# Feature rows of a finished superblock: computed by GpSimd, or by VectorE and ScalarE

## Chip, cores and metric

One core of a Trainium2 chip. The metric is the device time of one execution in microseconds (us). GpSimd is POOL in the profile, VectorE is DVE, ScalarE is ACT, TensorE is PE (its weight loads PEld), SyncE is SP.

## The reference, cut to what matters

```
x = x + gnn(layernorm(x), h0, a, temp, adj)        # x 4096x128, adj 4096x4096 of 0 and 1
x = x + ffn(layernorm(x), ...)                     # 8 experts, the 2 best used

gnn(x):
    e   = leaky_relu(x @ a[:F] + (x @ a[F:]).T, 0.2)
    U   = softmax(where(adj > 0, e, -9e15), axis=1)
    rowsum = sum(U * 0.5 U, axis=1);  coe = sigmoid(temp)
    feat = coe2 * (0.5 U@x - x*rowsum) + (1 - coe2) * (x + 0.5 U@x - x*rowsum)
    feat = sign(feat) * max(|feat| - 1e-6, 0)
    pu   = U @ feat                                # the second propagation
    ...                                            # a blend of pu, feat, h0, rowsum
```

So the 4096x4096 attention matrix is applied twice: in the first propagation to the rows x, in the second to the rows feat. The change lies in how feat is made from the first product.

## The kernel before, in words

**Attention without exponentials.** Because e is a leaky ReLU of a row term plus a column term, every softmax weight is a product of a row factor and a column factor, from one of two pairs (positive or negative branch). The kernel multiplies two masks by `v` (the rows x times the column factors, kept as a high and a low half in f16) and scales the two results by row factors afterwards. A mask tile is 128 source rows by 512 destination rows in `ring[:, 0]` (positive, made by ACT) or `ring[:, 1]` (negative, made by DVE).

**Loops.** The 4096 destination rows are 8 superblocks of 512 (`s`, 4 tiles of 128 each, `SB = 4`). In the first propagation each superblock runs over 32 source tiles as 4 steps (`b`, `step`) of 4 pairs (`p`) of two tiles. I number the 16 pairs of a superblock 0 to 15, so pair 4 is the first pair of step 1.

**Work of a pair.** PE transposes the comparison results of the pair two ahead into a bank of PSUM (`turn`, L998), DVE turns a transposed tile into a code of a byte in `edges` (`codes`, L670, two per pair), from which ACT makes the positive mask (`positive_masks`, L459) and DVE the negative one (`negative_masks`, L681), both two per pair; then PE multiplies masks by `v` (`sums`, L1014) and by small square factors (L1018) into the four accumulator banks. Twice a step ACT and DVE share the comparison of a loaded chunk of adj with zero (`edge_signs`, L451 and L602).

**Order and its bounds.** Each engine runs its own program in the order in which the code is written; semaphores couple them. PE runs `turn` of pair p+2 only after `code_done` of pair p, and the sums of pair p only after both masks of each tile (`pos_ready`, `neg_ready`). DVE makes the codes of pair p+1 before the negative masks of pair p, except after the last pair of a step, where the masks of both p-1 and p come in a row. The ring holds four tiles, two pairs; `ring_free` frees a slot when PE has used it.

**A finished superblock.** After the first pairs of the next superblock, in `step(s, 0, prev)`: ACT copies the accumulators' positive halves into `t1` with the row factor (`evacuate`, L470); DVE reduces the square sums (`read_squares`, L698) and adds the negative halves (`combine`, L690) after the codes of pair 1; that raises `combined`. POOL waits for it in `finish_rows`: `softmax_sums` (L342 to L353, with a reciprocal by DVE, `invert_sums`, in pair 2), `row_scales` (L358 to L377, all on 4 to 16 elements of a partition, then four operations at L381 that scale and shift the rows x in `xs`), and `features` (L387 to L400, seven operations on 128x512 f32). `feat_ready` lets SP store `xs` to `feat_dram`; `rows_done` frees `t1`, `loc` and the square sums for the next superblock. SP loads the rows x into `xs` (`rows`) a superblock ahead, and issues the chunks of adj (`next_chunks`) as ACT and DVE free them.

**The last superblock** is finished inside `propagate(0, None, None)`, the first superblock of the second propagation. There the 16 pairs have no codes, but ACT and DVE split the stored rows feat into `v` (`high_parts` L482, `low_parts` L653 and L659); pairs 6 to 9 also hold `weight_bounds` (L755). The rows of the last superblock itself are needed only at pair 14. The second propagation then goes on with seven more superblocks, with the expert layer of finished superblocks woven in.

Of the kernel before, what the change touches and what calls it, by code (L numbers as in the profile page):

```python
# [26 lines left out]
P = 128  # L27
N = 4096
F = 128
T = N // P  # L30
SB = 4
W = SB * P
S = T // SB
# [22 lines left out]
def program(nc, x, adj, h0, a, temp, gamma, beta, Wr, br, W1, b1, W2, b2, out):  # L56
    with ExitStack() as ctx:
# [3 lines left out]
        def sem(name):  # L61
            return ctx.enter_context(nc.semaphore(name))
# [97 lines left out]
        evac_done, acc_free = sem("evac_done"), sem("acc_free")  # L160
        xs_in, feat_ready, feat_out = sem("xs_in"), sem("feat_ready"), sem("feat_out")
        sums_ready, inverse_ready = sem("sums_ready"), sem("inverse_ready")
        combined, rows_done = sem("combined"), sem("rows_done")
        f_in = [sem(f"f_in{k}") for k in range(3)]
        v2_done, weights_in = sem("v2_done"), sem("weights_in")
# [120 lines left out]
        def _(pool):  # L286
# [69 lines left out]
            def row_scales(s):  # L356
                sl = ds(s * SB, SB)
                nc.gpsimd.tensor_tensor(cc[:, sl, 0], loc[:, 9], wts[:, sl, 0], ALU.mult)  # L358
                nc.gpsimd.tensor_tensor(cc[:, sl, 1], loc[:, 9], wts[:, sl, 2], ALU.mult)
                nc.gpsimd.tensor_copy(cc[:, sl, 2], loc[:, 6])  # L360

                nc.gpsimd.tensor_scalar(loc[:, 11], loc[:, 10], 0.5 / QS, None, ALU.mult)
                pool.drain()
                nc.gpsimd.tensor_tensor(loc[:, 11], loc[:, 11], loc[:, 8], ALU.mult)
                pool.drain()
                nc.gpsimd.tensor_tensor(rs[:, sl], loc[:, 13], loc[:, 11], ALU.add)
                nc.gpsimd.tensor_tensor(loc[:, 12], loc[:, 13], loc[:, 11], ALU.add)
                pool.drain()

                nc.gpsimd.tensor_scalar(loc[:, 13], loc[:, 12], -1.0, coe[:, 7:8], ALU.mult, ALU.add)  # L370
                pool.drain()
                nc.gpsimd.tensor_tensor(loc[:, 14], loc[:, 13], rstd[:, sl], ALU.mult)
                pool.drain()
                pool.wait_ge(xs_in, s * 16 + 16)
                nc.gpsimd.tensor_tensor(loc[:, 15], mean[:, sl], loc[:, 14], ALU.mult)
                pool.drain()
                nc.gpsimd.tensor_scalar(loc[:, 15], loc[:, 15], -1.0, None, ALU.mult)  # L377
                pool.drain()

                for t in range(SB):  # L380
                    nc.gpsimd.tensor_scalar(xs[:, t, :], xs[:, t, :], loc[:, 14, t:t + 1],  # L381
                                            loc[:, 15, t:t + 1], ALU.mult, ALU.add)

            def features(s):

                pu, mu = t1[:, :, 0:F], t1[:, :, F:2 * F]
                nc.gpsimd.tensor_tensor(pu, pu, mu, ALU.add)  # L387
                pool.drain()
                nc.gpsimd.tensor_tensor(pu, pu, loc[:, 9].unsqueeze(2).to_broadcast([P, SB, F]), ALU.mult)

                nc.gpsimd.tensor_tensor(mu, colmean[:].unsqueeze(1).to_broadcast([P, SB, F]),
                                        loc[:, 6].unsqueeze(2).to_broadcast([P, SB, F]), ALU.mult)
                pool.drain()
                nc.gpsimd.tensor_tensor(xs[:], xs[:], pu, ALU.add)
                pool.drain()
                nc.gpsimd.tensor_tensor(xs[:], xs[:], mu, ALU.add)
                pool.drain()
                nc.gpsimd.tensor_scalar(t1[:, :, 0:F], xs[:], -THRESH, THRESH, ALU.max, ALU.min)
                pool.drain()
                nc.gpsimd.tensor_tensor(xs[:], xs[:], t1[:, :, 0:F], ALU.subtract).then_inc(feat_ready, 1)  # L400
                pool.drain().then_inc(rows_done, 1)

            def finish_rows(s):
                pool.wait_ge(combined, s + 1)
                softmax_sums(s)
                row_scales(s)
                features(s)

            with pool.Fori(0, S, 1) as s:
                finish_rows(s)  # L410
# [21 lines left out]
        def _(act):  # L432
# [31 lines left out]
            def evacuate(s, pairs, weights):  # L464
# [4 lines left out]
                for t in range(SB):  # L469
                    nc.scalar.activation(t1[:, t, :], acc[t][:, 0:2 * F], ACT.Copy,  # L470
                                         scale=weights(s, t)).then_inc(evac_done, 1)

            def row_weight(s, t):
                return wts[:, ds(s * SB + t, 1), 0]

# [10 lines left out]
            def step(s, b, prev=None, first=False, last=False):  # L486
                n = s * B + b
                edge_signs(1, n * 16 + 16)
                for p in range(BP):
                    if p == BP // 2 and not last:  # L490
                        edge_signs(0, n * 16 + 32)
                    if first:
                        high_parts(xn, b * JB + 2 * p, QUARTERS[0:3])
                    positive_masks(s, b * JB + 2 * p, n * BP + p, p)
                    if prev is not None and p == 0:
                        evacuate(prev, s * PAIRS, row_weight)

            def superblock(s, first=False, last=False):
                step(s, 0, None if first else s - 1, first=first)
# [26 lines left out]
            def propagate(s, front, tail):  # L526


                for p in range(PAIRS):
# [9 lines left out]
                        positive_masks(s, 2 * p, (s + S) * PAIRS + p, p, coded=True)  # L539
                    if p == 0 and front is None and tail is None:  # L540
                        evacuate(S - 1, S * PAIRS, row_weight)
                    if front is None:
                        continue
                    if p == 0:
# [17 lines left out]
        def _(dve):  # L562
# [138 lines left out]
            def invert_sums(s):  # L701
                dve.wait_ge(sums_ready, s + 1)
                nc.vector.reciprocal(loc[:, 8], loc[:, 7]).then_inc(inverse_ready, 1)

            def row_weight(s, t):
                return wts[:, ds(s * SB + t, 1), 2]

# [3 lines left out]
            def step(s, b, prev=None, first=False, last=False):  # L711
                n = s * B + b
                for p in range(BP):
                    if p == 0:
                        edge_signs(1, n * 16 + 16)
                    if p == BP // 2 and not last:
                        edge_signs(0, n * 16 + 32)
                    codes(s, b, n, p)
                    if first:
                        low_parts(xn, b * JB + 2 * p, b * BP + p + 1, (),  # L720
                                  QUARTERS[0:3]).then_inc(v_done, 1)
                    if p:
                        negative_masks(s, b * JB + 2 * (p - 1), n * BP + (p - 1), p - 1)
                    if prev is not None and p == 1:
                        read_squares(s)
                        combine(prev, prev * SB, row_weight).then_inc(combined, 1)
                    if prev is not None and p == 2:
                        invert_sums(prev)
                negative_masks(s, b * JB + 2 * (BP - 1), n * BP + (BP - 1), BP - 1)

            def superblock(s, first=False, last=False):
                dve.wait_ge(thr_in, s * 16 + 16)
# [172 lines left out]
            def propagate(s, front, tail):  # L905


                for p in range(PAIRS):
                    if front is None and tail is None:
# [3 lines left out]
                                  QUARTERS[0:HI_ACT[p]]).then_inc(v2_done, 1)  # L913
                        if p == 2:
                            invert_sums(S - 1)
                        if p >= 6 and p < 10:
                            weight_bounds(p - 6)
                        if p == 10:
# [260 lines left out]
```

## Time and profile before

| | |
|---|---|
| median of 3 runs | 924.86 us (924.35 to 924.95) |
| the profiled execution, its span | 924.2 us |
| PE matmul busy | 835.7 us, 90% |
| DVE busy | 731.0 us, 79% |
| ACT busy | 664.6 us, 72% |
| POOL busy | 197.9 us, 21% |

No other time is given for the profiled execution than its span; it stands 0.7 us below the median. The first propagation lies between about 60 and 425 us of the span, the second behind it. In a row of a timeline the first number is the start in us from the span's start, the second the duration of the whole group of instructions; "x4" is their count, and in brackets stands how long the engine was idle before and what ended the wait. Matmuls overlap one another, so the spacing of starts, not a duration, gives their rate.

### The profile page before, as it was taken

What the parts mean: (1) busy time and instruction counts of PE and PEld (TensorE: products, weight loads), DVE (VectorE), ACT (ScalarE), POOL (GpSimd) and SP (SyncE); (2) the same over time, 40 slices, a digit from 0 to 9 for tenths busy, and PEclk for the clock granted to TensorE, in tenths of its full rate; (3) what the DMA queues carried; (4) which work ended last, traced back from release to release, by engine and by line L of the source; (5) the groups of instructions that cost most, each with busy time, mean ns of one, the idle gap of its engine ahead of it and who ended that gap; (6) DMA issues with size and microseconds to landing.
All of it is one profiled execution on the core that took longest, in us unless ns stands there. A gap on an engine that the chain in (4) does not pass through costs nothing.

```text
span 924.2 us, 27523 instructions
## 1 busy us (share of the span) xinstructions
PE 835.7 (90%) x8931; PEld 715.0 (77%) x8931; DVE 731.0 (79%) x1942; ACT 664.6 (72%) x921; POOL 197.9 (21%) x339
## 2 busy tenths in 40 slices
PE   1658899999999999998698999999999999999978
PEld 1647788888888888887576788888888888788846
DVE  7579999999999999998989676685867758577653
ACT  3378878787878787877677668677676877768543
POOL 2086151515151515151610101001010010101000
PEclk9679999999999999999999999999999999999979
DMA  6144566666666666654020101001010010100000
GB/s 183 60 148 139 186 203 199 203 198 201 201 197 203 194 204 193 195 160 127 24 75 6 36 2 46 1 11 34 11 34 0 11 34 11 34 0 24 22 12 12
DMA packets 58214, 88.60 MB, mean 96 GB/s; under 512 B 2712, under 2 KB 21696, under 8 KB 58176
## 3 DMA queue, kind: packets, MB, share of 16 engines
q1 hardware_dynamic: 56048, 81.82, 28.2%
q0 software_dynamic: 2128, 6.31, 2.3%
q8 instruction: 19, 0.31, 0.1%
q14 instruction: 19, 0.16, 0.1%
HBM read 83.91 MB, written 4.21 MB: 95 GB/s over the span
## 4 chain that ended last, share of the span: by engine, by line
PE 73%; DVE 14%; issue 4%; DVEq 3%; ACT 3%; DMA 1%; POOLq 1%; POOL 1%; SPq 0%; ACTq 0%
PE bank L1014 43%; PE bank L1111 12%; PE bank L1099 7%; PE bank L998 5%; DVE ring L681 3%; DVE v L659 2%; DVE edges L670 2%; DVE identb L880 1%; PE bank L987 1%; PE bank L1018 1%; PE bank L1081 1%; ACT ring L459 1%; DMA edges<-in_x 1%; PE bank L980 1%; DVEq L658 1%
## 5 line engine op out<-in xcount | busy, mean ns | idle before, releaser
L1014 PE MATMUL bank<-v,ring 128*128 128x256 f16 (+1 forms) x4096 | 550.2, 273 | 40.3 <-DVE ring L681 20.3
L459 ACT ACTIVATE ring<-edges,kpow 128x512 bf16 (+1 forms) x512 | 399.4, 809 | 114.4 <-PE bank L1018 39.2
L1014 PEld LDWEIGHTS bank<-v,ring 128*128 128x128 bf16 x4096 | 396.2, 98 | 107.9 <-issue 43.2
L1018 PE MATMUL bank<-sq,ring 128*128 (+1 forms) x2048 | 284.6, 167 | 0.0
L681 DVE TENSOR_SCALAR ring<-edges,kpow 128x512 bf16 (+1 forms) x512 | 249.4, 533 | 15.1 <-PE bank L1014 8.2
L670 DVE SCALAR_TENSOR_TENSOR edges<-thr,f,bank 128x512 f32 (+1 forms) x256 | 177.8, 740 | 22.9 <-PE bank L998 22.4
L1018 PEld LDWEIGHTS bank<-sq,ring 128*128 128x128 bf16 x2048 | 192.2, 96 | 3.6
L900 DVE SCALAR_TENSOR_TENSOR x<-bank,identb,x 128x128 f32<-128x128 f32 x256 | 72.0, 344 | 75.2 <-PE bank L1111 74.7
L1099 PE MATMUL bank<-z,stage 128*128 128x512 f16 x384 | 95.4, 385 | 0.9 <-DVE z L798 0.4
L451 ACT ACTIVATE nat<-stage 128x1536 bf16<-128x1536 f32 x64 | 94.1, 1470 | 0.9 <-DVEq L645 0.9
L998 PE MATMUL bank<-identb,nat 128*128 128x128 bf16 x1024 | 78.7, 220 | 13.5 <-POOLq L325 13.5
L419 POOL DMA_DIRECT2D xs<-in_x x8 | 6.4, 797 | 369.9 <-DVEq L891 304.2
L522 ACT ACTIVATE nat<-bank,bcol,bound 128x512 f32<-128x512 f32 x64 | 46.3, 773 | 40.4 <-PE bank L1099 40.3
L522 ACT ACTIVATE hT<-bank,bcol,bound 128x512 f32<-128x512 f32 x64 | 46.6, 779 | 39.6 <-PE bank L1099 39.6
L998 PEld LDWEIGHTS bank<-identb,nat 128*128 128x128 bf16 x1024 | 59.6, 98 | 15.5 <-issue 13.8
L1111 PEld LDWEIGHTS bank<-stage,nat 128*128 128x128 f32 x512 | 62.8, 193 | 4.8 <-issue 0.3
L1111 PEld LDWEIGHTS bank<-stage,hT 128*128 128x128 f32 x512 | 61.6, 192 | 5.3 <-ACT hT L522 1.8
L1111 PE MATMUL bank<-stage,hT 128*128 128x128 f32 x512 | 62.4, 275 | 1.6 <-ACT hT L522 1.6
L1099 PEld LDWEIGHTS bank<-z,stage 128*128 128x128 f16 x384 | 37.7, 99 | 33.7 <-issue 2.1
L1111 PE MATMUL bank<-stage,nat 128*128 128x128 f32 x512 | 62.8, 276 | 0.0
L342 POOL TENSOR_TENSOR loc<-loc,wts 128x16 f32<-128x16 f32 x8 | 3.4, 419 | 197.3 <-DVEq L692 197.3
L602 DVE TENSOR_SCALAR nat<-stage 128x512 bf16<-128x512 f32 x64 | 27.7, 433 | 3.0 <-issue 2.6
(184 smaller groups left out, 644.7 us busy)
## 6 DMA issues: line engine op xcount, KB each, us to landing
stage<-in_adj SPq DMA_DIRECT2D x64, 1024.0 KB, 5.5
edges<-in_x SPq DMA_DIRECT2D x4, 512.0 KB, 6.0
thr<-thr_dram SPq DMA_DIRECT2D x8, 256.0 KB, 5.5
xs<-in_x SPq DMA_DIRECT2D x8, 256.0 KB, 5.6
feat_dram<-xs SPq DMA_DIRECT2D x8, 256.0 KB, 4.7
xs<-in_x POOLq DMA_DIRECT2D x8, 256.0 KB, 3.3
nat<-in_L_gnn_h POOLq DMA_DIRECT2D x8, 256.0 KB, 4.0
nat<-feat_dram POOLq DMA_DIRECT2D x8, 256.0 KB, 3.8
```

The costliest lines, as they stand in the source:

```text
L451: nc.scalar.activation(natb[:, c, 0:SB - 1], adjc[:, c, 0:SB - 1], ACT.Sign).then_inc(gt_done, 1)
L459: nc.scalar.activation(ring[:, 0, (2 * p + q) % 4, :], edges[:, ds((jt + q) * N + s * W, W)], ACT.Relu, bias=kpow[:, 1, ds(jt + q, 1)], sc ...
L522: nc.scalar.activation(hT[e % 2][:, k, :], hb[k][:], ACT.Gelu, bias=bcol[:, e, k:k + 1], scale=bound[:, 6:7]).then_inc(h_ready, 1)
L602: nc.vector.tensor_scalar(natb[:, c, SB - 1], adjc[:, c, SB - 1], 0.0, None, ALU.is_gt).then_inc(gt2_done, 1)
L670: nc.vector.scalar_tensor_tensor(edges[:, ds(jt * N + s * W, W)], thr[:, 1, :], f2[:, ds(jt, 1)], tp[p % 2][:].bitcast(F16)[:, (q % 2) * W ...
L681: nc.vector.tensor_scalar(ring[:, 1, (2 * p + q) % 4, :], edges[:, ds((jt + q) * N + s * W, W)], 2.0, kpow[:, 2, ds(jt + q, 1)], ALU.is_eq ...
L900: ins = nc.vector.scalar_tensor_tensor(x2[:, t, :], yb[(e + 1) % 2][:, t * F:(t + 1) * F], wf[:, 0, t, e:e + 1], x2[:, t, :], ALU.mult, AL ...
L998: tr = nc.tensor.transpose(tp[p % 2][:].bitcast(BF16)[:, q * W + t * P:q * W + (t + 1) * P], natb[:, (p * 2) // CH % 2, t, k * P:(k + 1) * ...
L1014: mm = nc.tensor.matmul(acc[t][:, g * 2 * F:(g + 1) * 2 * F], lhs, v[:, g, ds(jt + q, 1), :], start=lead and g == 0, stop=False, skip_grou ...
L1018: mm = nc.tensor.matmul(sqb[:, o:o + 6], lhs, sq[:, ds(jt + q, 1), g, :], start=lead and g == 0 and t == 0, stop=False, skip_group_check=True)
L1099: mm = nc.tensor.matmul(hb[k][:], w1[:, i, e, k * P:(k + 1) * P], z[:, j], start=(i + j == 0), stop=(i == 1))
L1111: mm = nc.tensor.matmul(yb[(e + 1) % 2][:, t * F:(t + 1) * F], hT[e % 2][:, k, t * P:(t + 1) * P], w2s[:, e, k, :], start=(k == 0), stop=( ...
```

## The change

POOL keeps the sums and the small scales and raises a new semaphore `scales_ready`. The four operations that scale and shift the rows x move to ACT (`own_rows`), the rest of `features` to DVE, each called at the end of step 0 of the next superblock (behind the masks of pair 3), and for the last superblock behind pair 4 of `propagate(0, None, None)`. DVE waits for ACT's `xs_ready`. Two products by broadcast vectors that were operations of their own on POOL become part of eight fused multiply-adds on 128x128.

```diff
@@ gpsimd, row_scales
                 pool.drain()
-                pool.wait_ge(xs_in, s * 16 + 16)
                 nc.gpsimd.tensor_tensor(loc[:, 15], mean[:, sl], loc[:, 14], ALU.mult)
                 pool.drain()
                 nc.gpsimd.tensor_scalar(loc[:, 15], loc[:, 15], -1.0, None, ALU.mult)
-                pool.drain()
-                for t in range(SB):
-                    nc.gpsimd.tensor_scalar(xs[:, t, :], xs[:, t, :], loc[:, 14, t:t + 1],
-                                            loc[:, 15, t:t + 1], ALU.mult, ALU.add)
-
-            def features(s):
-                pu, mu = t1[:, :, 0:F], t1[:, :, F:2 * F]
-                nc.gpsimd.tensor_tensor(pu, pu, mu, ALU.add)
...
-                nc.gpsimd.tensor_tensor(xs[:], xs[:], t1[:, :, 0:F], ALU.subtract).then_inc(feat_ready, 1)
-                pool.drain().then_inc(rows_done, 1)
+                pool.drain().then_inc(scales_ready, 1)
@@ scalar
+            def own_rows(s):
+                act.wait_ge(scales_ready, s + 1)
+                act.wait_ge(xs_in, s * 16 + 16)
+                for t in range(SB):
+                    ins = nc.scalar.activation(xs[:, t, :], xs[:, t, :], ACT.Identity, scale=loc[:, 14, t:t + 1],
+                                               bias=loc[:, 15, t:t + 1])
+                ins.then_inc(xs_ready, 1)
@@ scalar, step (after the loop over p)
+                if prev is not None:
+                    own_rows(prev)
@@ scalar, propagate
+                    if p == 4 and front is None and tail is None:
+                        own_rows(S - 1)
@@ vector
+            def features(s):
+                pu = t1[:, :, 0:F]
+                nc.vector.tensor_tensor(pu, pu, t1[:, :, F:2 * F], ALU.add)
+                dve.drain()
+                dve.wait_ge(xs_ready, s + 1)
+                for t in range(SB):
+                    nc.vector.scalar_tensor_tensor(xs[:, t, :], pu[:, t, :], loc[:, 9, t:t + 1], xs[:, t, :],
+                                                   ALU.mult, ALU.add)
+                dve.drain()
+                for t in range(SB):
+                    nc.vector.scalar_tensor_tensor(xs[:, t, :], colmean[:], loc[:, 6, t:t + 1], xs[:, t, :],
+                                                   ALU.mult, ALU.add)
+                dve.drain()
+                nc.vector.tensor_scalar(pu, xs[:], -THRESH, THRESH, ALU.max, ALU.min)
+                dve.drain()
+                nc.vector.tensor_tensor(xs[:], xs[:], pu, ALU.subtract).then_inc(feat_ready, 1)
+                dve.drain().then_inc(rows_done, 1)
@@ vector, step (behind the negative masks of the last pair)
+                if prev is not None:
+                    features(prev)
@@ vector, propagate (between low_parts and negative_masks)
+                        if p == 4:
+                            features(S - 1)
```

## Rows read from the trace of the kernel before

**Rows 1.** Page part 4: the chain that ended last, shares of the span by engine.

```profile
PE 73%; DVE 14%; issue 4%; DVEq 3%; ACT 3%; DMA 1%; POOLq 1%; POOL 1%; SPq 0%; ACTq 0%
```

**Rows 2.** Busy time by stretch: length, PE, PEld, DVE, ACT, POOL, granted clock, DMA, GB/s.

```profile
230.00:280.00 50.00, 47.64 (x706) 42.38 (x706) 46.06 (x87) 40.31 (x49) 16.82 (x29) 1.00 0.61 193
```

**Rows 3.** Timeline of PE, pairs 4 to 9 of a superblock.

```profile
257.39 0.61 PE L998 MATMUL bank<-identb,nat 128*128 128x128 bf16 x8
257.83 0.27 PE L1014 MATMUL bank<-v,ring 128*128 x1
...
260.10 0.61 PE L998 MATMUL bank<-identb,nat 128*128 128x128 bf16 x8
...
266.80 0.61 PE L998 MATMUL bank<-identb,nat 128*128 128x128 bf16 x8
...
269.39 0.61 PE L998 MATMUL bank<-identb,nat 128*128 128x128 bf16 x8
...
272.45 0.61 PE L998 MATMUL bank<-identb,nat 128*128 128x128 bf16 x8
```

**Rows 4.** Timeline of DVE, the same superblock.

```profile
251.60 1.67 DVE L681 TENSOR_SCALAR ring<-edges,kpow 128x512 bf16 x4
253.18 0.42 DVE L602 TENSOR_SCALAR nat<-stage 128x512 bf16<-128x512 f32 x1
253.52 1.40 DVE L670 SCALAR_TENSOR_TENSOR edges<-thr,f,bank 128x512 f32 x2
...
262.55 3.94 DVE L681 TENSOR_SCALAR ring<-edges,kpow 128x512 bf16 x4
```

**Rows 5.** Timeline of POOL, the same superblock.

```profile
247.82 0.46 POOL L342 TENSOR_TENSOR loc<-loc,wts 128x16 f32<-128x16 f32 x1 [24.97 <-DVEq L692]
...
255.76 0.22 POOL L377 TENSOR_SCALAR loc<-loc 128x4 f32<-128x4 f32 x1 [0.16 <-issue]
256.16 2.44 POOL L381 TENSOR_SCALAR xs<-xs,loc 128x128 f32<-128x128 f32 x4 [0.17 <-issue]
...
267.43 1.27 POOL L400 TENSOR_TENSOR xs<-xs,t 128x512 f32<-128x512 f32 x1
```

**Rows 6.** Timeline of ACT: last masks of step 0; the row operation of the prologue.

```profile
252.51 0.81 ACT L459 ACTIVATE ring<-edges,kpow 128x512 bf16 x1 [0.17 <-PE bank L1018]
```

```profile
17.30 6.27 ACT L441 ACTIVATE edges<-edges,rstd 128x128 f32<-128x128 f32 x16 [0.73 <-DVEq L589]
```

**Rows 7.** Timeline of DVE, second propagation: operations of the shapes that are added.

```profile
484.10 0.69 DVE L807 TENSOR_TENSOR t<-t 128x512 f32<-128x512 f32 x1
...
489.25 1.14 DVE L825 SCALAR_TENSOR_TENSOR xs<-nat,loc,xs 128x128 f32<-128x128 f32 x4
```

**Rows 8.** Timeline of PE around an idle stretch at the second propagation's start.

```profile
430.37 3.47 PE L1014 MATMUL bank<-v,ring 128*128 128x256 f16 x16 [2.93 <-DVE t L690]
...
434.23 1.91 PE L1014 MATMUL bank<-v,ring 128*128 128x256 f16 x16
...
436.42 1.91 PE L1014 MATMUL bank<-v,ring 128*128 128x256 f16 x16
...
453.67 2.90 PE L1014 MATMUL bank<-v,ring 128*128 128x256 f16 x16 [4.09 <-DVE ring L681]
```

**Rows 9.** Busy time by stretch, columns as in rows 2.

```profile
430.00:432.00 2.00, 1.63 (x9) 0.84 (x10) 1.86 (x7) 2.00 (x5) 0.24 (x1) 0.63 1.07 330
432.00:434.00 2.00, 2.00 (x11) 1.56 (x10) 1.93 (x8) 1.65 (x5) 0.74 (x3) 0.52 0.74 234
```

**Rows 10.** Timeline of DVE, propagate(0): masks of pairs 4, 6, 7, 8, 9.

```profile
440.41 0.88 DVE L681 TENSOR_SCALAR ring<-edges,kpow 128x512 bf16<-128x512 uint8 x2
...
446.30 1.65 DVE L681 TENSOR_SCALAR ring<-edges,kpow 128x512 bf16<-128x512 uint8 x2
...
453.05 1.21 DVE L681 TENSOR_SCALAR ring<-edges,kpow 128x512 bf16<-128x512 uint8 x2
...
457.74 0.87 DVE L681 TENSOR_SCALAR ring<-edges,kpow 128x512 bf16<-128x512 uint8 x2
...
461.07 0.87 DVE L681 TENSOR_SCALAR ring<-edges,kpow 128x512 bf16<-128x512 uint8 x2
```

**Rows 11.** Timeline of POOL, the last superblock.

```profile
442.16 0.22 POOL L377 TENSOR_SCALAR loc<-loc 128x4 f32<-128x4 f32 x1 [0.16 <-issue]
```

More of the change, by code:

```diff
@@ L162, in program @@
         sums_ready, inverse_ready = sem("sums_ready"), sem("inverse_ready")
+        scales_ready, xs_ready = sem("scales_ready"), sem("xs_ready")
         combined, rows_done = sem("combined"), sem("rows_done")
@@ L377, in row_scales @@
                 nc.gpsimd.tensor_scalar(loc[:, 15], loc[:, 15], -1.0, None, ALU.mult)
-                pool.drain()
-                for t in range(SB):
-                    nc.gpsimd.tensor_scalar(xs[:, t, :], xs[:, t, :], loc[:, 14, t:t + 1],
-                                            loc[:, 15, t:t + 1], ALU.mult, ALU.add)
-            def features(s):
-                pu, mu = t1[:, :, 0:F], t1[:, :, F:2 * F]
-                nc.gpsimd.tensor_tensor(pu, pu, mu, ALU.add)
[L388 to L399, printed above, removed]
-                nc.gpsimd.tensor_tensor(xs[:], xs[:], t1[:, :, 0:F], ALU.subtract).then_inc(feat_ready, 1)
-                pool.drain().then_inc(rows_done, 1)
+                pool.drain().then_inc(scales_ready, 1)
             def finish_rows(s):
@@ L406, in finish_rows @@
                 row_scales(s)
-                features(s)
             with pool.Fori(0, S, 1) as s:
```

## The prediction

> **What bounds the kernel now.** I read the chain of waits first: its largest share by far is PE's, DVE's comes next, POOL has almost none [rows 1]. That only says that POOL is not on the path by its own instructions; it does not say that POOL costs nothing. So the next view is the busy time by stretch in the steady part of the first propagation: PE 47.64 of 50 us at the full granted clock (1.00, the 2.4 GHz level), and DVE 46.06 of 50 right behind it [rows 2]. The reader is to see two engines close to full, PE ahead by a hair, and no room on DVE for a long visitor.
>
> The third view is PE's timeline. Transposes mark the pairs, and an undisturbed pair takes 2.59 us (266.80 to 269.39). Between 257.39 and 260.10 it is 2.71, from 260.10 to 266.80 lie two pairs in 6.70, and from 269.39 to 272.45 one in 3.06 [rows 3]. Against 2.6 each that is 0.1, 1.5 and 0.5: some 2.1 us are lost in this stretch. The stretch is the one in which POOL computes the rows, 256.16 to 268.7 [rows 5]. On DVE's timeline of the same time four negative masks take 3.94 us, while the same four outside POOL's stretch take 1.67 [rows 4]. So the present path runs: POOL's large operations slow DVE's masks, the masks come late, PE waits. The superblock change has waits of its own, for the accumulators; the edit leaves those alone.
>
> **What it removes.** (a) POOL's four operations at L381 and seven on 128x512. On POOL they are free, since nobody waits for POOL; their price is the slowed masks. I take the full 2.1 us per superblock as given back. Its bounds are 0 (if something else slowed the masks) and 2.3, the excess of the four masks alone, 3.94 - 1.67. Both new engines' operands lie where POOL now reads only 4 to 16 elements, so I see no new slowing.
>
> **What it adds, per superblock (7 times in the first propagation).** I follow the engines by the clock of the superblock in the rows.
>
> (b) DVE ends the masks of pair 3 at 253.18 (that is where its next instruction starts) [rows 4]. It now starts `features`: the addition of 128x512, 0.69 us [rows 7], until 253.9, and then it waits for `xs_ready`.
>
> (c) POOL's small chain is unchanged: from L342 at 247.82 to the place where L381 starts, 256.16 [rows 5]. It takes 8.3 us, because it is some twenty dependent operations with a drain between most, and the reciprocal by DVE in it. `scales_ready` comes at about 256.15, 2.3 us after DVE has begun to wait. The semaphore `xs_in` moves from POOL's program to ACT's; its load was asked for a superblock ahead, so I cost it at nothing (cover: that whole superblock; without it a load's landing would be added to this wait).
>
> (d) ACT ends its masks of pair 3 at 252.51 + 0.81 = 253.3 [rows 6] and waits too, 2.9 us. Then four operations: the sixteen of this shape in the prologue took 6.27 us [rows 6], 0.39 from start to start with a single one at about 0.48, so 3 x 0.39 + 0.48 = 1.65. With 0.1 for each hand-over (the trace has 0.18 from the end of L377 to the start of L381, a drain included [rows 5]; bounds 0 and 0.2) `xs_ready` reaches DVE at 256.15 + 0.1 + 1.65 + 0.1 = 258.0. Queued behind ACT's wait are the comparison of the next chunk and the positive masks of pair 4; behind DVE's, its comparison, the codes of pairs 4 and 5 and the negative masks of pair 4. SP's next chunk is asked for only when those comparisons are done, so it moves back with them, and still has two pairs of PE's time before it is used: nothing.
>
> (e) The rest of `features` on DVE: two groups of four at 1.14 each [rows 7], 1.2 with the drain; the clip, whose form the trace does not have: a one-input operation from the same shape took 0.42 [rows 4], a two-input one 0.69 [rows 7], and I take 0.5 with its drain, nearer to the first since it reads one tensor; the subtraction 0.7. Together 3.6 (3.4 to 4.0). DVE goes on at 261.6. All told it gives 8.4 us to the block, 4.3 of work and 4.1 of waiting.
>
> (f) What PE sees. PE would start the transposes at 257.39, for which it needs the codes of pair 4, and the sums of pair 4 at 257.83 [rows 3]. DVE after 261.6 needs the comparison (0.34 from start to start), two codes (1.31, the 1.40 of the pair less its overlap with the next), two more (1.31), and the first mask (0.48 = 1.67 less three starts of 0.40) [rows 4], plus 0.1: 265.1. ACT is earlier: free at 257.9, its masks need only the codes. So PE starts pair 4 at 265.1 in place of 257.8, a hole of **7.3 us**, with one group of transposes in it. Bounds: 6.5 and 8.3 from the ends above. Nothing makes it good afterwards: per pair DVE needs 1.31 for codes, 0.8 for masks and half a comparison, 2.3 in all, so it keeps up with PE's 2.6 but PE itself cannot go faster than that.
>
> (g) The clock. After 2.93 us without a matmul the granted clock was 0.63 and then 0.52 in the two stretches that follow, that is the 1.2 GHz level for most of the time [rows 9], and the sixteen matmuls took 3.47 us where later ones take 1.91; from start to start 3.86 (430.37 to 434.23) in place of 2.19 (434.23 to 436.42), so 1.7 [rows 8]. After the wait of 4.09 us the same sixteen took 2.90, 1.0 more [rows 8]. In the first propagation a hole of over 5 us before the transposes and over 1 behind them is longer than both. I take **1.6 us** a superblock, near the longer case; bounds 0 and 1.7. The Trainium skill (TensorE: Matmul & The Clock Gate, Terms) prices a throttled stretch at its length times one minus the clock's share; on the 3.86 us that would be 1.93 and the total 2.3 us higher. The measured spacing decides here.
>
> Per superblock: 7.3 + 1.6 - 2.1 = 6.8, and seven times that is **47.6 us**.
>
> **The last superblock.** DVE reaches `features` at 440.41; POOL's L377 starts at 442.16 [rows 10, 11]. `scales_ready` at 442.55, `xs_ready` seen at 444.4, done at 448.0: the masks of pair 4 come 7.6 us later. Here PE is paced by DVE up to pair 10, since the bounds of the weights make a pair of DVE 3.33 us (457.74 to 461.07), longer than PE's 2.2 to 2.4; so DVE's total counts, and the low clock behind the hole is hidden. POOL's stretch costs DVE 6.75 - 3.33 = 3.4 (446.30 to 453.05) and 4.69 - 3.33 = 1.4 (453.05 to 457.74), 4.8 in all, which comes back [rows 10]. Net **+2.8** (1 to 5). The store of feat comes earlier, and it had time to spare.
>
> **The sum.** 47.6 + 2.8 = 50.4 us. On the span of 924.2 that is 974.6; the median stood 0.7 above the span, so **975.3 us**, 5.4% slower. The shape of the result is that the work is cheap (4.3 us of DVE against 2.3 and more given back), and the wait in front of it is not.
>
> **The rivals.**
> R1, the clock holds. The hole is as computed, but the transposes inside it keep the clock up. For it: all through the first propagation the granted clock is 1.00 over losses of up to 1.5 us in two pairs [rows 2, 3]; against it: rows 9. Time: 975.3 - 7 x 1.6 = 964.1.
> R2, no wait. If the scales are there when DVE comes, only 4.3 us of work is added: masks of pair 4 at 253.18 + 4.3 + 0.34 + 1.31 + 1.31 + 0.48 + 0.1 = 261.0, a hole of 3.2, less 2.1, plus 1.6 of clock (the hole is still over 2.93): 2.7 x 7 = 18.9, and 4.3 - 4.8 = -0.5 at the end: 943.3. Against it: POOL's chain would have to be 4 us shorter than its 8.3, and nothing in the diff touches it but one met wait. The Trainium skill (Perfetto Trace Analysis, Optimizing Scalar/DVE Operations) warns that moving operations between GpSimd and DVE might not help, because they share a port of SBUF; that would be a result of about this kind, a trade in which both sides nearly cancel.
> R3, faster. Place: the sums of pair 4. If DVE leads PE by more than the visitor takes, the visitor is free and only the refund is left: 924.9 - 7 x 2.1 - 0.5 = 909.7. It decides from a lead of 4.3 us on if the scales are early, 8.4 if not; in the rows the lead is small: DVE does the codes of pair 4 only at 253.5, for a use at 257.4, and the ring holds just two pairs.
> R4, an echo. The late engines meet a second wait in each superblock, one as large as the largest group in rows 3 (1.5) with another low clock (1.6): 7 x 3.1 = 21.7, 997.0. For it: codes, masks and transposes wait for one another in a ring of two pairs. Against it: the slow pair gives DVE time to get ahead.
> R5, the change doesn't give back what it says: DVE's masks stay slow for another reason. Then 7 x 2.1 + 4.8 are missing: 994.8.
>
> **How the numbers follow.** My forecast 0.58; R1 0.17; R4 0.12; R2 0.05; R5 0.05; R3 0.03. The forecast's own spread, from the bounds of the hole, of the clock and of the end, is about 967 to 984. For 8 in 10 the range goes down to R1 with its own spread and part of the way to R4: 958 to 990. A measurement of this kernel tells about 0.2% from no change. Faster by more than that is R3, 0.03; within it 0.01, where R2 would have to lose its clock price and half its hole; slower 0.96.
>
> **What would show each step.** In the profile after: masks at L681's new line of about 0.4 us from start to start everywhere (a); POOL busy down by about 12 us per superblock (256.16 to 268.7 less the gaps) [rows 5]; a wait of DVE on ACT's row operation of about 4.1 us and of ACT on POOL's last small operation of about 2.9, eight times each (b to d); PE without matmuls for 5 to 6 us, transposes, a wait again, and a pair at the granted clock of 0.5 behind it (f, g); superblocks of the first propagation 6.8 us longer; the second propagation from pair 11 of its first superblock on unchanged. I am wrong if DVE does not wait, if the clock stays at 1.00 through the hole, or if a superblock has a second new wait.

## The result, and the profile after

The changed kernel took **983.8 us** (median of 4 runs, 980.9 to 986.4) against 924.6 for the kernel before: ratio 1.0645, 95% interval 1.0617 to 1.0673. It is 59 us slower; 975.3 had been forecast, with 958 to 990 as the range. The profiled execution has a span of 979.2 us in a run of 980.9.

The first view is part 5 of the page (columns: busy us, mean ns | idle before and its releaser). DVE's negative masks, before:

```profile
L681 DVE TENSOR_SCALAR ring<-edges,kpow 128x512 bf16 (+1 forms) x512 | 249.4, 533 | 15.1 <-PE bank L1014 8.2
```

and after, with the waits that are new:

```profile
L670 DVE TENSOR_SCALAR ring<-edges,kpow 128x512 bf16 (+1 forms) x512 | 225.6, 487 | 16.1 <-PE bank L1026 8.1
...
L1010 PE MATMUL bank<-identb,nat 128*128 128x128 bf16 x1024 | 83.6, 229 | 57.9 <-DVE edges L659 44.9
...
L701 DVE SCALAR_TENSOR_TENSOR xs<-t,loc,xs 128x128 f32<-128x128 f32 x32 | 9.1, 347 | 31.9 <-ACT xs L454 31.9
```

The masks have got 24 us back, as hoped for. But DVE now stands idle for 31.9 us in front of its first group of fused operations (a product and a sum in one instruction), and PE for 44.9 us in front of its transposes: seven waits of about 6.4.

One superblock shows how. The timeline of DVE after:

```profile
272.10 1.67 DVE L670 TENSOR_SCALAR ring<-edges,kpow 128x512 bf16 x4
273.68 0.68 DVE L697 TENSOR_TENSOR t<-t 128x512 f32<-128x512 f32 x1
278.50 1.14 DVE L701 SCALAR_TENSOR_TENSOR xs<-t,loc,xs 128x128 f32<-128x128 f32 x4 [4.13 <-ACT xs L454]
279.72 1.14 DVE L705 SCALAR_TENSOR_TENSOR xs<-colmean,loc,xs 128x128 f32<-128x128 f32 x4
280.94 0.43 DVE L708 TENSOR_SCALAR t<-xs 128x512 f32<-128x512 f32 x1
281.44 0.69 DVE L710 TENSOR_TENSOR xs<-xs,t 128x512 f32<-128x512 f32 x1
282.44 0.43 DVE L591 TENSOR_SCALAR nat<-stage 128x512 bf16<-128x512 f32 x1 [0.31 <-issue]
282.81 2.72 DVE L659 SCALAR_TENSOR_TENSOR edges<-thr,f,bank 128x512 f32 x4
285.44 0.88 DVE L670 TENSOR_SCALAR ring<-edges,kpow 128x512 bf16 x2
```

Of 8.8 us (273.68 to 282.44) 4.1 are a wait. It is ACT's, and ACT's is POOL's:

```profile
276.82 1.65 ACT L454 ACTIVATE xs<-xs,loc 128x128 f32<-128x128 f32 x4 [2.99 <-POOLq L378]
```

PE's timeline of the same stretch:

```profile
275.30 0.61 PE L1010 MATMUL bank<-identb,nat 128*128 128x128 bf16 x8
...
284.46 1.01 PE L1010 MATMUL bank<-identb,nat 128*128 128x128 bf16 x8 [6.43 <-DVE edges L659]
...
286.22 0.39 PE L1026 MATMUL bank<-v,ring 128*128 x1 [0.75 <-DVE ring L670]
...
290.10 0.90 PE L1010 MATMUL bank<-identb,nat 128*128 128x128 bf16 x8
292.98 0.61 PE L1010 MATMUL bank<-identb,nat 128*128 128x128 bf16 x8
```

PE would have begun the sums of pair 4 at 275.30 + 2.59 + 0.44 = 278.33 by the spacing of [rows 3]; it begins at 286.22. The hole is 7.9 us. The pair behind it then takes 3.88 us from sums to transposes in place of 2.27 (257.83 to 260.10 in [rows 3]), the next 2.88 in place of 2.59. The busy time by stretch says why (columns as in [rows 2], the clock is the third number from the end):

```profile
282.00:284.00 2.00, 0.00 (x0) 0.00 (x0) 1.69 (x4) 0.33 (x1) 0.00 (x0) 0.50 0.00 0
...
286.00:288.00 2.00, 1.78 (x15) 1.41 (x16) 2.00 (x5) 1.97 (x2) 0.00 (x0) 0.50 0.85 330
...
290.00:292.00 2.00, 2.00 (x27) 1.87 (x26) 0.74 (x2) 0.81 (x1) 0.00 (x0) 0.82 0.94 330
```

The granted clock fell to 0.50, the 1.2 GHz level, inside the hole, stayed there through the first pair and rose early in the second.

The length of a superblock can be read from an operation that comes once in each, DVE's reduction of the square sums. Before, the first and the eighth of them:

```profile
107.44 0.20 DVE L698 TENSOR_REDUCE loc<-bank 128x16 f32<-128x48 f32 x1
...
429.46 0.20 DVE L698 TENSOR_REDUCE loc<-bank 128x16 f32<-128x48 f32 x1
```

and after:

```profile
103.89 0.20 DVE L687 TENSOR_REDUCE loc<-bank 128x16 f32<-128x48 f32 x1
...
481.51 0.20 DVE L687 TENSOR_REDUCE loc<-bank 128x16 f32<-128x48 f32 x1
```

Seven superblocks took 322.0 us and now take 377.6: 46.0 and 53.9 each, **7.9 more**, where 6.8 had been forecast. In front of the first of them this execution is 3.6 us shorter, and behind the last one 2.9 longer; 7 x 7.94 - 3.6 + 2.9 = 55, the difference of the spans.

The last superblock, DVE and then PE:

```profile
492.44 0.68 DVE L697 TENSOR_TENSOR t<-t 128x512 f32<-128x512 f32 x1
496.15 1.14 DVE L701 SCALAR_TENSOR_TENSOR xs<-t,loc,xs 128x128 f32<-128x128 f32 x4 [3.02 <-ACT xs L454]
```

```profile
500.54 3.57 PE L1026 MATMUL bank<-v,ring 128*128 128x256 f16 x16 [7.51 <-DVE ring L670]
```

### The profile page after: what moved, and what is told of

The parts are those of the page before. It is cut to its first block, busy times and chain, and to the rows that moved or that the text cites. A ratio compares the mean times of both kernels' runs of the same rounds, so it can differ in the third digit from the quotient of the medians.

```text
span 979.2 us, 27547 instructions
## 1 busy us (share of the span) xinstructions
PE 846.0 (86%) x8931; PEld 721.6 (74%) x8931; DVE 736.2 (75%) x2030; ACT 677.7 (69%) x953; POOL 104.4 (11%) x251
## 4 chain that ended last, share of the span: by engine, by line
PE 64%; DVE 14%; issue 7%; POOLq 4%; ACT 4%; DVEq 3%; POOL 2%; DMA 1%; SPq 0%; ACTq 0%
PE bank L1026 38%; PE bank L1123 11%; PE bank L1111 7%; PE bank L1010 4%; DVE ring L670 2%; DVE edges L659 2%; DVE v L648 1%; DVE identb L890 1%; ACT xs L454 1%; PE bank L1093 1%; PE bank L999 1%; PE bank L1030 1%; DVE xs L705 1%; DVE xs L701 1%; DMA edges<-in_x 1%
## 5 line engine op out<-in xcount | busy, mean ns | idle before, releaser
L1026 PE MATMUL bank<-v,ring 128*128 128x256 f16 (+1 forms) x4096 | 559.2, 277 | 40.5 <-DVE ring L670 25.5
L1026 PEld LDWEIGHTS bank<-v,ring 128*128 128x128 bf16 x4096 | 403.4, 99 | 111.8 <-issue 41.6
L1030 PE MATMUL bank<-sq,ring 128*128 (+1 forms) x2048 | 292.0, 170 | 0.0
L670 DVE TENSOR_SCALAR ring<-edges,kpow 128x512 bf16 (+1 forms) x512 | 225.6, 487 | 16.1 <-PE bank L1026 8.1
L1030 PEld LDWEIGHTS bank<-sq,ring 128*128 128x128 bf16 x2048 | 194.9, 96 | 2.2
L1010 PE MATMUL bank<-identb,nat 128*128 128x128 bf16 x1024 | 83.6, 229 | 57.9 <-DVE edges L659 44.9
L1010 PEld LDWEIGHTS bank<-identb,nat 128*128 128x128 bf16 x1024 | 63.7, 102 | 61.0 <-issue 46.0
L701 DVE SCALAR_TENSOR_TENSOR xs<-t,loc,xs 128x128 f32<-128x128 f32 x32 | 9.1, 347 | 31.9 <-ACT xs L454 31.9
```

What stands on the lines that cost most here:

```text
L670: nc.vector.tensor_scalar(ring[:, 1, (2 * p + q) % 4, :], edges[:, ds((jt + q) * N + s * W, W)], 2.0, kpow[:, 2, ds(jt + q, 1)], ALU.is_eq ...
L701: nc.vector.scalar_tensor_tensor(xs[:, t, :], pu[:, t, :], loc[:, 9, t:t + 1], xs[:, t, :], ALU.mult, ALU.add)
L1010: tr = nc.tensor.transpose(tp[p % 2][:].bitcast(BF16)[:, q * W + t * P:q * W + (t + 1) * P], natb[:, (p * 2) // CH % 2, t, k * P:(k + 1) * ...
L1026: mm = nc.tensor.matmul(acc[t][:, g * 2 * F:(g + 1) * 2 * F], lhs, v[:, g, ds(jt + q, 1), :], start=lead and g == 0, stop=False, skip_grou ...
L1030: mm = nc.tensor.matmul(sqb[:, o:o + 6], lhs, sq[:, ds(jt + q, 1), g, :], start=lead and g == 0 and t == 0, stop=False, skip_group_check=True)
```

## The experiments

Theory: POOL's large operations slowed the masks by what [rows 3] show, and giving that back is real; but the block that DVE takes over contains a wait for POOL's small chain, and what lies behind it in DVE's program comes later by wait plus work, a hole in PE that also costs its clock. Rivals: the masks were slow for another reason; the work on DVE costs and not the wait; the slow pairs behind a hole are late masks and not the clock.

**The refund alone.** The kernel before without POOL's row operations; the raw rows are stored, so the result is not the reference's.

```diff
@@ kernel before, gpsimd
-                for t in range(SB):
-                    nc.gpsimd.tensor_scalar(xs[:, t, :], ...)
@@ features
-                (the seven operations)
+                pool.drain().then_inc(feat_ready, 1)
                 pool.drain().then_inc(rows_done, 1)
```

> The kernel before, with POOL's row operations left out: the four at L381 and the seven of features are gone, the raw rows x are stored as feat, so both the sums' small chain and the stores stay. It measures the refund alone. Theory (POOL's large operations slow DVE's masks, 2.1 us a superblock and 4.8 at the last one): 924.6 - 14.7 - 4.8 = 905, and four negative masks in a row take 1.67 us everywhere. Rival R5 (the masks are slow for another reason): 924.6, masks still up to 3.94.

Measured: 906.4 us (903.4 to 908.3), ratio 0.9804 (0.9763 to 0.9845). The masks, in part 5 of its page:

```profile
L663 DVE TENSOR_SCALAR ring<-edges,kpow 128x512 bf16 (+1 forms) x512 | 225.4, 487 | 16.8 <-PE bank L996 9.8
```

The same 487 ns as in the changed kernel. 18.3 us came back where 19.5 were computed; the rival of another reason is out. Its seven superblocks take 308.3 us (105.97 to 414.27 by the same reduction), 2.0 less each than before. So POOL, with almost nothing on the chain of waits, cost the kernel 2% through DVE. The traces show only that the masks are slow while POOL's large operations run (up to 1.49 us for one) and never over 0.70 elsewhere; the Trainium skill (SBUF — State Buffer, SBUF: two separate sides) names the mechanism, a pair of ports that DVE's fast forms and GpSimd take from each other for a whole instruction. By that rule the trace agrees.

**The same block without the wait.** It leaves out the scales, so this result is not the reference's either. What `xs_ready` had protected is protected by waits for `scales_ready` further on, which the cut does not show.

```diff
@@ changed kernel, scalar, own_rows
-                act.wait_ge(scales_ready, s + 1)
-                act.wait_ge(xs_in, s * 16 + 16)
                 for t in range(SB):
-                    ins = nc.scalar.activation(xs[:, t, :], xs[:, t, :], ACT.Identity, ...)
-                ins.then_inc(xs_ready, 1)
+                    nc.scalar.activation(x2[:, t, :], ident[:], ACT.Identity, ...)
@@ vector, features
-                dve.wait_ge(xs_ready, s + 1)
+                dve.wait_ge(xs_in, s * 16 + 16)
@@ both groups of four
-                    ... loc[:, 9, t:t + 1] ...   ... loc[:, 6, t:t + 1] ...
+                    ... small[:, 5, 6:7] ...     ... small[:, 5, 6:7] ...
```

> The changed kernel with the same DVE block at the same place, but nothing to wait for: its factors are a constant 0 that lies ready instead of the scales (so feat is the raw rows), and ACT's four operations write a spare tile and wait for nothing. Theory (of the hole of 7.9 us, 4.1 is waiting): the hole shrinks to about 3.7, less 2.1, plus 1 to 2 of low clock: 924.6 + 7 x 2.7 - 0.5 = 943 (935 if the clock holds). Rival (the work itself costs, DVE being full): 975 or more. Rival (the visitor is free once it does not wait): 910.

Measured: 952.6 us (950.0 to 955.5), ratio 1.0301 (1.0258 to 1.0344). PE's timeline at the same place:

```profile
267.09 0.61 PE L1013 MATMUL bank<-identb,nat 128*128 128x128 bf16 x8
272.28 0.61 PE L1013 MATMUL bank<-identb,nat 128*128 128x128 bf16 x8 [2.45 <-DVE edges L659]
274.04 0.39 PE L1029 MATMUL bank<-v,ring 128*128 x1 [1.16 <-DVE ring L670]
277.49 0.61 PE L1013 MATMUL bank<-identb,nat 128*128 128x128 bf16 x8
```

Without the wait 31.2 us of the loss are gone: the wait is over half of it. In the profiled executions a superblock is 4.0 us shorter (seven take 349.8 in place of 377.6), and DVE reaches the masks of pair 10 in the last one 2.6 earlier. The hole is 3.9 us (274.04 against 267.09 + 2.59 + 0.44) where 3.7 was expected, and the pair behind it still runs slow (3.45 in place of 2.27; 3.8 in the mean of seven). 943 had been expected; of the 9.6 us more, over 6 are the low clock, which cost 2.0 a superblock here where about 1 had been put in. Neither rival (975 or more, 910) is near.

**The same block, later.**

```diff
@@ scalar and vector, superblock
-    own_rows(prev) / features(prev) at the end of step 0
+    own_rows(s - 1) / features(s - 1) behind step 1
```

> The changed kernel with both calls moved from the end of step 0 to the end of step 1, four pairs or 10 us later; the last superblock as changed. Nothing is left out. Theory: the scales are long there, so DVE's wait of 4.1 us goes and its block of 4.3 stays in one piece: hole about 3.5, less 2.1, plus up to 1.6 of clock, 7 x 2.5, and 3 at the end: 945 (935 if the clock holds). Rival (the work costs, not the wait): 980. Rival (place decides nothing, the block is free without a wait): 912.

Measured: 962.1 us (958.0 to 962.5), ratio 1.0400 (1.0357 to 1.0443); 17 above the expectation, though 22 better than the change. The first two lines are from DVE, the rest from PE:

```profile
277.58 0.68 DVE L697 TENSOR_TENSOR t<-t 128x512 f32<-128x512 f32 x1
279.24 1.14 DVE L701 SCALAR_TENSOR_TENSOR xs<-t,loc,xs 128x128 f32<-128x128 f32 x4 [0.98 <-ACT xs L454]
```

```profile
285.19 0.61 PE L1010 MATMUL bank<-identb,nat 128*128 128x128 bf16 x8 [3.33 <-DVE edges L659]
286.93 0.39 PE L1026 MATMUL bank<-v,ring 128*128 x1 [1.13 <-DVE ring L670]
290.80 1.01 PE L1010 MATMUL bank<-identb,nat 128*128 128x128 bf16 x8
294.32 0.61 PE L1010 MATMUL bank<-identb,nat 128*128 128x128 bf16 x8
```

The hole is 4.8 us (286.93 against 279.13, the start of the transposes before, + 2.59 + 0.44) where 3.5 was expected, and the low clock costs more. DVE still waits 0.98 us, not for the scales but for ACT, which does its four operations at the same place of its own program. And the low clock lasts into a second pair: 3.87 and 3.52 us in place of 2.27 and 2.59, 2.5 us together. The last superblock, left as changed, kept its wait.

**The low clock by itself.**

```diff
@@ changed kernel, tensor, superblocks 1 to 7, between step 0 and step 1
+                for k in range(48):
+                    nc.tensor.matmul(bank[7][:, 0:2 * F], identb[:], v[:, 0, k % T, :], start=True, stop=True)
```

> The changed kernel with 48 extra matmuls of 128x256 into an unused bank, put on PE between step 0 and step 1 of superblocks 1 to 7, where it sits in the hole of 6.4 us. Their results are never read. Theory (a part of the loss is the low clock behind the hole, 1.2 to 2.7 us each time in the trace of the changed kernel): they keep the array busy for about 5 us, the first pairs behind the hole run at 2.27 and 2.6 again, and seven times 1.2 to 2.7, about 15, comes back: 968. Rival (the first pairs are slow for another reason, such as late masks): 983 or more, as the changed kernel.

Measured: 971.9 us (971.3 to 972.4), ratio 1.0510 (1.0485 to 1.0536): 12 us below the changed kernel, for 336 matmuls of useless work. PE in it:

```profile
281.70 0.61 PE L1011 MATMUL bank<-identb,nat 128*128 128x128 bf16 x8 [1.16 <-DVE edges L660]
283.44 0.28 PE L1027 MATMUL bank<-v,ring 128*128 x1 [1.13 <-DVE ring L671]
285.73 0.61 PE L1011 MATMUL bank<-identb,nat 128*128 128x128 bf16 x8
288.33 0.61 PE L1011 MATMUL bank<-identb,nat 128*128 128x128 bf16 x8
```

Here the pairs behind the hole take 2.29 and 2.60 again, and so they do in five of the seven superblocks. In the other two the clock fell all the same (0.50 from 232 to 234), with PE idle between the filling and the sums for no more than 1.2 us at a time:

```profile
230.04 0.28 PE L1027 MATMUL bank<-v,ring 128*128 x1 [1.13 <-DVE ring L671]
233.38 1.01 PE L1011 MATMUL bank<-identb,nat 128*128 128x128 bf16 x8
```

```profile
232.00:234.00 2.00, 2.00 (x21) 1.63 (x20) 0.61 (x2) 0.89 (x2) 0.00 (x0) 0.50 0.47 73
```

So R1's premise is wrong, the clock does fall in the changed kernel, and filling the hole gives 12 us back, 1.7 a superblock. That is not the whole price: the pairs behind the seven holes lost 14.3 us in the changed kernel and still 3.2 here. The four runs lie within 1.1 us of each other, the four of the changed kernel within 5.4.

**ACT's part alone.**

```diff
@@ changed kernel: own_rows on ACT as changed; features back on POOL
+                pool.wait_ge(xs_ready, s + 1)
                 nc.gpsimd.tensor_tensor(xs[:], xs[:], pu, ALU.add)
```

> One part of the change alone: ACT computes the scaled rows (own_rows at the end of step 0, as changed), POOL keeps the seven operations of features and waits for ACT. Theory (a wait in an engine's program holds up what is queued behind it): ACT waits 2.9 us for the scales and then has its comparison and the masks of pair 4 before it, which come at about 260.2 in place of 257.8 on the clock of the superblock before: a hole of 2.3, and most of POOL's slowing of the masks stays: 924.6 + 7 x 2.3 + 1 = 942. Rival (only DVE's wait matters, ACT has time to spare): 922 to 926.

Measured: 938.0 us (934.0 to 938.7), ratio 1.0148 (1.0123 to 1.0172). ACT's 1.65 us of work, with the wait in front of it, cost 13 us, for both hold up the comparison that PE's transposes need. The table of waits of its first propagation (us in total, times, longest) has a new row:

```profile
PE bank L1008 <- ACT nat L448: 11.2, 7, 1.6
```

ACT had a fifth of its time free (40.31 of 50 busy in [rows 2]); that did not help. The rival that only DVE's wait matters is out.

**Laid out over many pairs.**

```diff
@@ scalar: own_rows(s - 1) behind pair 5
@@ vector: features cut into parts 0 to 4
+            PARTS = {(1, 1): 0, (1, 3): 1, (2, 1): 3, (2, 2): 4}    # (step, pair in it): part
+                if late is not None and b == 1:                     # end of step 1
+                    feature_part(late, 2)
```

> The changed kernel with the block cut into five parts and laid behind single pairs: ACT's rows after pair 5, DVE's addition after the codes of pair 5, the first group of four after pair 7's, the second at the end of step 1, clip and subtraction in step 2; in the last superblock at pairs 5 (ACT) and 6 (DVE). Nothing is left out. Theory: no part is over 1.2 us and DVE has about 0.3 us a pair to spare and a lead of up to a pair, so nearly all holes close and the refund stays: 924.6 - 14.7 + 7 x 0.4 - 1 = 912, faster than before by over 1%. Rival (DVE has no room for 4.3 us anywhere in a superblock): 925 or more.

Measured: 929.9 us (927.5 to 932.7), ratio 1.0068 (1.0047 to 1.0088). 54 of the 59 us are gone, but it is still 0.7% slower than the kernel before, and 912 had been expected. DVE's timeline:

```profile
261.62 1.14 DVE L704 SCALAR_TENSOR_TENSOR xs<-t,loc,xs 128x128 f32<-128x128 f32 x4
262.99 0.88 DVE L671 TENSOR_SCALAR ring<-edges,kpow 128x512 bf16 x2 [0.23 <-issue]
263.79 1.13 DVE L709 SCALAR_TENSOR_TENSOR xs<-colmean,loc,xs 128x128 f32<-128x128 f32 x4
265.11 0.43 DVE L592 TENSOR_SCALAR nat<-stage 128x512 bf16<-128x512 f32 x1 [0.18 <-issue]
```

DVE stands idle for 0.1 to 0.3 us behind each part, for the drain and the restart, and the parts lie so close that DVE has no other gap. Finer cutting tested that.

```diff
+            PARTS = {(1, 2): 0, (1, 3): 1, (2, 1): 2, (2, 2): 3, (2, 3): 4, (3, 1): 5, (3, 2): 6}
@@ gpsimd, finish_rows
+                pool.wait_ge(feat_ready, s + 1)
+                pool.dma_start(feat_v[:, ds(s * SB, SB), :], xs[:]).then_inc(feat_out, 16)
```

> The block in seven parts of at most 0.7 us over pairs 6 to 14 of the superblock (addition; then one tile's two fused operations behind each of four pairs; clip; subtraction), in the last superblock over pairs 6 to 9. The store of the rows is issued by POOL, since SP's place for it would hold up the chunks of adj. Nothing is left out. Theory (in the version of five parts DVE ran without a gap over pairs 7 to 10 and PE waited 2.9 us there, for DVE's spare time is about 0.3 us a pair): over nine pairs nearly all fits, a superblock takes about 44.6 in place of 46.7 us, and the hole of 6.6 at the last superblock falls apart into ones of about 1: 929.9 - 7 x 2.1 - 2 = 914. Rival (DVE's total is the limit: 43.8 with no rows plus what does not fit): 925 or more.

Measured: 940.5 us (939.8 to 942.5), ratio 1.0180 (1.0162 to 1.0199): worse by 10.6, the rival's side. Seven starts instead of five, and rows that are stored later, which holds back the loads that open the second propagation. The profiles tell the two apart in part: from one superblock to the next it is 47.5 us in place of 46.7, and DVE's wait for the first stored rows of the second propagation is 6.5 us in place of 2.7.

**Room made on DVE.** The runs that follow move DVE's quarter of the comparison to ACT.

```diff
@@ scalar, edge_signs
-                nc.scalar.activation(natb[:, c, 0:SB - 1], adjc[:, c, 0:SB - 1], ACT.Sign).then_inc(gt_done, 1)
+                nc.scalar.activation(natb[:, c], adjc[:, c], ACT.Sign).then_inc(gt_done, 1)
@@ vector, edge_signs
-                nc.vector.tensor_scalar(natb[:, c, SB - 1], adjc[:, c, SB - 1], 0.0, None,
-                                        ALU.is_gt).then_inc(gt2_done, 1)
```

With seven parts:

> As the version of seven parts, and ACT also takes DVE's quarter of the comparison of adj with zero (L602, 0.34 us eight times a superblock), as one operation of 128x2048 in place of 128x1536. Theory (DVE's spare time decides): DVE gains 2.7 us a superblock, ACT pays about 3.4 of its 8 spare ones, all of DVE's holes close and a superblock takes 43.8 as with no rows: 924.6 - 14.7 - 0.5 = 909. Rival (ACT, now without room, makes the masks late): 920 or more.

928.0 us (925.4 to 930.1), ratio 1.0039 (1.0026 to 1.0053): 12.5 better than without the move, not the 31 expected. With five parts, one more step apart:

> The version of five parts (behind pairs 5, 7, 9, 11 and at the end of step 2; at the last superblock behind the low parts of pairs 6 to 9), stores by SP as changed, and ACT takes DVE's quarter of the comparison. Nothing is left out. Theory (the seven parts lost because each drain and restart of DVE costs 0.2 to 0.3 us beside the work, and late stores held up the second propagation; five parts with DVE's 2.7 us of comparison gone fit): a superblock of about 44.2 in place of 45.9, 924.6 - 11 - 1 = 913, faster than the kernel before by over 1%. Rival (ACT is the new limit): 922 or more.

923.2 us (919.2 to 925.1), ratio 0.9981 (0.9968 to 0.9995), where 913 had been expected. Its table of waits names the next limit:

```profile
ACT nat L425 <- DMA stage<-in_adj: 14.5, 6, 2.7
```

SP holds the next chunk of adj behind the store of the rows, and these are now finished two steps later. The control:

> A control: the kernel before, with POOL's features as they were, and only the quarter of the comparison moved from DVE to ACT. Theory (PE's loss of 2.1 us a superblock is DVE being late by the 3.3 us that POOL's stretch takes from it; 0.34 less in each half step gives DVE a lead back, but a row of four masks of 3.94 us still breaks it): 1 us a superblock is won, 917. Rival (ACT's longer comparison makes its masks late): 925 or more. If it comes out at or below the version of five parts with the same move, the move is the gain and the change is not.

921.9 us (919.5 to 923.5), ratio 0.9963 (0.9949 to 0.9978). 917 had been expected. The kernel before with that one move is as good as the whole change with it. And with the stores moved to POOL, which is idle:

```diff
@@ sync: store_features taken out; gpsimd, finish_rows
+                pool.wait_ge(feat_ready, s + 1)
+                pool.dma_start(feat_v[:, ds(s * SB, SB), :], xs[:]).then_inc(feat_out, 16)
```

> The version of five parts with the comparison on ACT, and the rows stored by POOL in place of SP. Nothing is left out. Theory (in that version ACT waited 2.4 us a superblock for a chunk of adj, since SP held it back behind the store of rows that are now finished two steps later; POOL has nothing else to do): the wait goes, a superblock takes 44.3 in place of 45.3 us, 923.2 - 7 = 916, below the control's 921.9, so that the change, placed well, is worth something of its own. Rival (the wait was covered, the rest of DVE's and ACT's load sets the pace): 921 or more, no better than the control.

**919.2 us** (917.0 to 921.6), ratio 0.9941 (0.9920 to 0.9962). The wait for adj is gone from the table, but only 4 of its 14.5 us have come back; 916 had been expected. It is the fastest version that computes everything and beats both kernels, the one before by 0.6%; against the control's 0.9963 its interval overlaps, so whether the moved rows as such gain anything there stays open. Its superblocks are 0.8 us shorter than those of seven parts with the same move and the same stores (44.8 against 45.5). The kernel without rows is 13 us below it, though it does not have the move; what rows cost beside the move was not measured.

## Why the prediction was right, and where its sizes were off

**What bounds the kernel** held: PE, with DVE's masks late in POOL's stretch. The refund was sized at 2.1 a superblock and 4.8 at the end, 19.5 in all; measured alone it is 18.3, and 2.0 a superblock.

**The wait** (steps b to d) held to a tenth: DVE waits 4.1 us, forecast 4.1; ACT 3.0, forecast 2.9; ACT's four operations 1.65, forecast 1.65; the clip 0.43, inside the bounds of 0.42 and 0.69, nearer to the lower end than the 0.5 with drain that was taken.

**The hole** (step f) was sized at 7.3 and is 7.9. Two small terms were missing. DVE's restart behind its last drain: the subtraction starts at 281.44 and the comparison at 282.44, 1.0 where 0.7 was taken. And PE's start of the sums, 0.3 behind the first mask (285.44 + 0.48 to 286.22) where 0.1 was taken. 0.6 x 7 = 4.2 us.

**The clock** (step g) fell as said, but 1.6 was one pair's worth. In the profiled execution the two pairs behind the seven holes lost 2.5, 2.6, 1.2, 1.9, 2.3, 2.5 and 1.3 us, 2.0 in the mean, since the low clock often reached into the second pair: 0.4 x 7 = 3 us. The Trainium skill's price (TensorE: Matmul & The Clock Gate, Terms), half of the throttled time, would give 1.94 on the 3.88 us of the first pair shown, which lost 1.6, as the row had it. This estimate comes near the measured 2.0 by chance: it prices the first pair higher than it measured, and the second pair is not in it.

**The last superblock** was forecast at +2.8. The masks of pair 10, behind which PE sets the pace again, after and before:

```profile
518.77 0.87 DVE L670 TENSOR_SCALAR ring<-edges,kpow 128x512 bf16<-128x512 uint8 x2
```

```profile
464.20 0.88 DVE L681 TENSOR_SCALAR ring<-edges,kpow 128x512 bf16<-128x512 uint8 x2
```

Counted from that superblock's reduction (481.51 and 429.46) they come at 37.26 and came at 34.74, so +2.5. The wait was 3.0 where 3.3 follow from 441.1 and 444.4. The same reading gives -4.9 without rows (4.8 had been put in for POOL's stretch) and -0.1 without the wait (-0.5), so that DVE sets the pace there is borne out. The +2.9 of the whole stretch behind the reduction agrees partly by luck: behind pair 10 it holds another 0.4, and there the kernels without rows and without the wait are 1.4 and 2.2 us longer than the kernel before, for reasons that stay open.

So the sum per superblock was 7.3 + 1.6 - 2.1 = 6.8 against a measured 7.9 + 2.0 - 2.0 = 7.9, which is also the spacing of superblocks. The forecast of 974.6 for the span stands against 979.2: 8 us too little for the seven, less 3.6 by which the prologue happened to be shorter. The median took 0.7 more than the span for granted; the profiled run is listed 1.7 above its span (980.9 against 979.2), and the median another 2.9 above that, with the runs spread over 5 us.

Of the rivals, **R1** fell with the clock row and the filled hole. **R2**, no wait, is what the second experiment built: 943.3 was computed and 952.6 measured: its hole was 3.9 and not 3.2, its low clock 2.0 and not 1.6, and the last stretch +2.1 and not -0.5. **R3**, faster, had its condition (a lead of DVE that hides the block) and even the layout over many pairs with more room on DVE (919.2) did not reach it. **R4**, an echo, did not come as a second wait; a part of its price did, as the low clock of the second pair. **R5** is refuted by the refund.

## What to carry to other kernels

- When work moves to an engine that others wait for, price the wait in front of it as well as the work, and everything that is queued behind it: here 4.1 us of waiting made a superblock 4.0 us longer, the 4.3 us of work with the low clock behind them 5.9 (50.0 in place of 44.0 without rows), and 1.65 us of work behind a wait, on an engine with room, cost 13 us in all.
- An engine with no share in the chain of waits can still slow one that has: compare the same instruction inside and outside the other's stretch (3.94 against 1.67 us for four masks) before it is called free. Then ask whether the engine that would take the work over has the room; without it, 18 us of refund buys nothing.
- A late visitor is best cut into a few parts and not into many, since each has a drain and a restart: here seven parts cost 0.8 us a superblock more than five, twice. And a moved producer moves its store and what is queued behind that.

## What the runs showed of the hardware

Where DVE went on with other work behind a drain, it stood idle for 0.1 to 0.3 us; inside the block an operation behind a drain followed within 0.1 (280.94 + 0.43 to 281.44). The low clock cost as much behind a hole half as long: in the kernel without the wait (3.9 us against 7.9) the two pairs behind the hole lost 2.0 us in the mean of seven, as in the changed kernel.

The prologue varies from one execution to the next. Before, the 64 small products of it, and the same in the changed kernel, in which nothing of it was altered:

```profile
24.92 11.08 PE L987 MATMUL bank<-acol,edges 128*128 128x2 f32 x64
```

```profile
23.48 9.61 PE L999 MATMUL bank<-acol,edges 128*128 128x2 f32 x64
```

They begin 1.4 us earlier and take 1.5 us less. A difference of 3 us between single executions of this kernel is therefore no evidence for a version; the superblocks' spacing, read inside one execution, does not hold this part.
